# One-hot tables for the count matrix made for four node groups by one tensor-tensor comparison, and read by TensorE with a stride

### What does this kernel compute?

```python
h = relu(layernorm(x) * gamma + beta)                     # layer 0's input
summed = segment_sum(h[src], dst, n)                      # in every layer
deg = segment_sum(ones, dst, n)
agg = summed / maximum(deg, 1.0)[:, None]
out = agg @ W_l.T + b_l + h @ W_r.T
...
x = layernorm(x + layer0(x))
x = layernorm(x + layer3(relu(layer2(relu(layer1(x))))))
```

### What was edited?

Both tables of four consecutive groups are made by one instruction each. The tables get the group as their innermost dimension (`[P, 196, 4]` and `[P, 128, 4]`), the iota is stored four times over, and the comparison takes a second tensor, the four columns of keys broadcast along the width, in place of a scalar. TensorE reads one group of a table with a step of four f16 elements, weights and moving operand alike. The ring holds two tables of four groups (it was four of one); TensorE waits once in four groups, and VectorE writes a table once the group four before its first has been counted. To make room, `ones` and two rows of `vec` move to memory of the first phase (one more DMA and one more small instruction or two there), and the chunks' one-hot tables compare with a packed copy of the iota, `places`.

```diff
--- before.py
+++ after.py
@@ -39,7 +39,8 @@
 PT = 7
 WL = 2 * KH * D
 W_BATCH = 4
-HOTS = 4
+HB = 4
+RING = 2
 assert GP * GC == NG and NT % PT == 0 and 2 * KW <= 512 and GW * GP >= NS * SG
 assert NS * 2 - 1 == DT and NT - DT == NS - 1 and NS % 2 == 1
 
@@ -74,10 +75,9 @@
     def __init__(self, mem):
         self.ident = mem.sb("ident", [P, P])
         self.ident16 = mem.sb("ident16", [P, P], F16)
-        self.ones = mem.sb("ones", [P, P])
         self.eps = mem.sb("eps", [P, 1])
-        self.iota = mem.sb("iota", [P, KW], F16)
-        self.vec = mem.sb("vec", [P, 6, D])
+        self.iota = mem.sb("iota", [P, KW, HB], F16)
+        self.vec = mem.sb("vec", [P, 4, D])
         self.key_t = mem.sb("key_t", [P, GW * GP], F16)
         self.lo_t = mem.sb("lo_t", [P, GW * GP], F16)
         self.chunk_src = mem.sb("chunk_src", [P, CC * GP], I32)
@@ -111,9 +111,11 @@
         self.w_dram = nc.dram_tensor("w_dram", (P, LAYERS, 2 * WL), F16, kind="Internal").ap()
         self.h_out = sem("h_out")
         sb, sem, ps = part.sb, part.sem, part.ps
+        shared.ones = sb("p_ones", [P, P])
         self.unscale = sb("p_unscale", [P, LAYERS])
         self.after = sb("p_after", [P, LAYERS])
         self.bound = sb("p_bound", [P, LAYERS])
+        self.affine = sb("p_affine", [P, 2, D])
         self.vec_abs = sb("p_vec_abs", [P, 6 * D])
         self.vec_max = sb("p_vec_max", [P, 6])
         self.stats = sb("p_stats", [P, PT, 6])
@@ -189,9 +191,11 @@
         dve.wait_ge(self.bound_in, 16)
         nc.vector.tensor_scalar(self.w_abs.bitcast(I32), self.w_all.rearrange("p l n -> p (l n)").bitcast(I32),
                                 0x7FFFFFFF, None, ALU.bitwise_and).then_inc(self.abs_done, 1)
-        self.link(dve, nc.vector.tensor_scalar(
-            self.vec_abs[:].bitcast(I32), vec[:].rearrange("p v d -> p (v d)").bitcast(I32), 0x7FFFFFFF, None,
-            ALU.bitwise_and))
+        for first, part in ((0, vec), (4 * D, self.affine)):
+            flat = part[:].rearrange("p v d -> p (v d)")
+            self.link(dve, nc.vector.tensor_scalar(
+                self.vec_abs[:, first:first + flat.shape[1]].bitcast(I32), flat.bitcast(I32), 0x7FFFFFFF, None,
+                ALU.bitwise_and))
         self.link(dve, nc.vector.tensor_reduce(self.vec_max[:], self.vec_abs[:].rearrange("p (v d) -> p v d", v=6),
                                                AX_X, ALU.max))
 
@@ -228,9 +232,11 @@
         link(nc.vector.tensor_scalar_mul(self.w_unscale[:], self.w_max[:], 2.0 ** -14))
         link(nc.vector.reciprocal(self.w_scale[:], self.w_unscale[:]))
         link(nc.vector.tensor_tensor(self.c_root[:], self.c_root[:], self.w_unscale[:], ALU.mult))
-        for row, factor in ((1, self.after[:, 1:2]), (2, self.after[:, 2:3]), (4, self.scale[:, 0:1]),
-                            (5, self.scale[:, 0:1])):
+        for row, factor in ((1, self.after[:, 1:2]), (2, self.after[:, 2:3])):
             link(nc.vector.tensor_scalar(vec[:, row, :], vec[:, row, :], factor, None, ALU.mult))
+        for row in range(2):
+            link(nc.vector.tensor_scalar(self.affine[:, row, :], self.affine[:, row, :], self.scale[:, 0:1], None,
+                                         ALU.mult))
 
     def split_weights(self, dve):
 
@@ -281,13 +287,13 @@
         last.then_inc(self.x_normed, 1)
 
     def pieces(self, dve, it):
-        nc, vec, xn = self.nc, self.sh.vec, self.x_norm[it % 2]
+        nc, affine, xn = self.nc, self.affine, self.x_norm[it % 2]
         hi, lo = (self.hp[:, 0, it * PT:(it + 1) * PT, part, :] for part in range(2))
         if it == W_BATCH:
             dve.wait_ge(self.w_out, 16)
         dve.wait_ge(self.x_normed, it + 1)
-        self.link(dve, nc.vector.tensor_tensor(xn, xn, vec[:, 4:5, :].to_broadcast([P, PT, D]), ALU.mult))
-        self.link(dve, nc.vector.tensor_tensor(xn, xn, vec[:, 5:6, :].to_broadcast([P, PT, D]), ALU.add))
+        self.link(dve, nc.vector.tensor_tensor(xn, xn, affine[:, 0:1, :].to_broadcast([P, PT, D]), ALU.mult))
+        self.link(dve, nc.vector.tensor_tensor(xn, xn, affine[:, 1:2, :].to_broadcast([P, PT, D]), ALU.add))
         self.link(dve, nc.vector.tensor_scalar_max(hi, xn, 0.0))
         nc.vector.scalar_tensor_tensor(out=lo, in0=xn, scalar=0.0, in1=hi, op0=ALU.max,
                                        op1=ALU.subtract).then_inc(self.x_pieces, 1)
@@ -366,7 +372,9 @@
                          ).then_inc(heads_in, 16)
             feat.load_weights(sp)
             sp.dma_start(sh.vec[:].rearrange("p v d -> p (v d)"),
-                         vectors.rearrange("p v d -> p (v d)")).then_inc(params_in, 16)
+                         vectors[:, 0:4, :].rearrange("p v d -> p (v d)")).then_inc(params_in, 16)
+            sp.dma_start(feat.affine[:].rearrange("p v d -> p (v d)"),
+                         vectors[:, 4:6, :].rearrange("p v d -> p (v d)")).then_inc(params_in, 16)
             for it in range(BATCHES):
                 feat.load(sp, it)
                 if it == W_BATCH - 1:
@@ -382,7 +390,7 @@
             nc.gpsimd.iota(first_dst[:], pattern=[[GD * GP, GC]], base=0, channel_multiplier=GD,
                            allow_small_or_imprecise_dtypes=True).then_inc(made, 1)
             nc.gpsimd.memset(sh.ident[:], 0.0).then_inc(made, 1)
-            nc.gpsimd.iota(sh.iota[:], pattern=[[1, KW]], base=0, channel_multiplier=0,
+            nc.gpsimd.iota(sh.iota[:], pattern=[[1, KW], [0, HB]], base=0, channel_multiplier=0,
                            allow_small_or_imprecise_dtypes=True).then_inc(made, 1)
             nc.gpsimd.memset(sh.ones[:], 1.0).then_inc(made, 1)
             nc.gpsimd.memset(sh.eps[:], EPS).then_inc(made, 1)
@@ -473,7 +481,7 @@
             link(nc.vector.tensor_scalar(row_f[:], row_f[:], -1.0, 0.0, ALU.add, ALU.max))
             link(nc.vector.tensor_tensor(row_f[:, GC:GC + CC], row_f[:, GC:GC + CC], plan_t[:, 1, :], ALU.add))
             nc.vector.tensor_copy(row_i[:], row_f[:]).then_inc(rows_ready, 1)
-            dve.wait_ge(params_in, 16)
+            dve.wait_ge(params_in, 32)
             feat.magnitudes(dve)
             feat.scales(dve, ps_t[6:8])
             batches(0, FIRST)
@@ -880,6 +888,11 @@
     body(Strip(layer, (NS - 1) // 2, 0))
 
 
+def ring(g):
+
+    return g // HB % RING
+
+
 def chunk_at(h):
 
     return range(-(-h * CH // CHUNKS_END), min(CH, -(-(h + 1) * CH // CHUNKS_END)))
@@ -924,8 +937,8 @@
         self.deg_dram = nc.dram_tensor("f_deg_dram", (NPAD,), F32, kind="Internal").ap()
         sb, ps, sem = mem.sb, mem.ps, mem.sem
         self.a_sb = sb("f_a", [P, 2, NT, SW], F16)
-        self.hot_key = sb("f_hot_key", [P, HOTS, KW], F16)
-        self.hot_lo = sb("f_hot_lo", [P, HOTS, P], F16)
+        self.hot_key = sb("f_hot_key", [P, RING, KW, HB], F16)
+        self.hot_lo = sb("f_hot_lo", [P, RING, P, HB], F16)
         self.w_dram = features.w_dram
         self.w = sb("f_w", [P, 2, 2, 2, KH, D], F16)
         self.sums = sb("f_sums", [P, KH, SW])
@@ -934,6 +947,7 @@
         self.msg = sb("f_msg", [P, CH, 2 * D], F16)
         self.hot_dst = sb("f_hot_dst", [P, sum(CHUNK_WIDTH)], F16)
         self.idx = sb("f_idx", [P, 2, CH], I32)
+        self.places = sb("f_places", [P, P], F16)
         self.pace = sb("f_pace", [P, 2])
         self.root_t = sb("f_root_t", [P, 2, KH, P], F16)
         self.y = sb("f_y", [P, D])
@@ -999,11 +1013,13 @@
         def count(strip, g):
 
             n = strip.s * SG + g
+            r = ring(g)
             if g % 2 == 0:
                 wait(pe, self.a_built, strip.s * (SG // 2) + g // 2 - 1)
-            pe.wait_ge(self.hot_done, 2 * n + 2)
+            if g % HB == 0:
+                pe.wait_ge(self.hot_done, strip.s * (2 * SG // HB) + 2 * (g // HB) + 2)
             nc.tensor.matmul(self.ps_build[:, g // 2 % 2, (g % 2) * KW:(g % 2 + 1) * KW],
-                             self.hot_lo[:, g % HOTS, :], self.hot_key[:, g % HOTS, :],
+                             self.hot_lo[:, r, :, g % HB], self.hot_key[:, r, :, g % HB],
                              start=True, stop=True).then_inc(self.counted, 1)
 
         def turn(strip, u):
@@ -1203,18 +1219,21 @@
 
         def hot(strip, g):
 
+            if g % HB:
+                return
             n = strip.s * SG + g
-            wait(dve, self.counted, n - HOTS + 1)
-            nc.vector.tensor_scalar(self.hot_key[:, g % HOTS, :], sh.iota[:, 0:KW], sh.key_t[:, bass.ds(n, 1)], None,
-                                    ALU.is_equal).then_inc(self.hot_done, 1)
-            nc.vector.tensor_scalar(self.hot_lo[:, g % HOTS, :], sh.iota[:, 0:P], sh.lo_t[:, bass.ds(n, 1)], None,
-                                    ALU.is_equal).then_inc(self.hot_done, 1)
+            r = ring(g)
+            wait(dve, self.counted, n - (RING - 1) * HB)
+            for hot_t, column, width in ((self.hot_key, sh.key_t, KW), (self.hot_lo, sh.lo_t, P)):
+                nc.vector.tensor_tensor(hot_t[:, r], sh.iota[:, 0:width, :],
```

(5 more changed lines are left out.)

### Where does the old version spend its time?

How to read it: one execution, slowest core, us unless ns; L and a number is a source line. 1 busy time by engine, 2 the same in 40 slices (tenths; PEclk the granted TensorE clock), 3 DMA queues, 4 the chain that set the end, 5 groups by cost and what they waited for, 6 DMA issues and landing times. The chain is left out here.

```text
span 2313.4 us, 66193 instructions
## 1 busy us (share of the span) xinstructions
PE 2049.6 (89%) x22544; PEld 1804.4 (78%) x22544; DVE 1246.9 (54%) x5030; ACT 553.2 (24%) x1138; POOL 1280.4 (55%) x1579
## 2 busy tenths in 40 slices
PE   1006998898889897999999999999999999999998
PEld 1003887777778776999999998999999989999997
DVE  6886998798889873333333332333333334444444
ACT  4124554454445441111111111111111111111111
POOL 3303354454445432776666637766666377666663
PEclk8556999999999997999999999999999999999999
DMA  3514545455454465666666656666666566666664
GB/s 130 169 64 110 189 160 179 158 167 185 143 205 152 142 235 196 213 226 215 213 213 213 211 177 234 226 220 217 218 221 219 186 234 238 229 225 226 227 227 138
DMA packets 140907, 448.33 MB, mean 194 GB/s; under 512 B 34880, under 2 KB 91328, under 8 KB 131760
## 3 DMA queue, kind: packets, MB, share of 16 engines
q1 hardware_dynamic: 81088, 283.70, 32.0%
q0 software_dynamic: 59632, 162.22, 23.8%
HBM read 350.56 MB, written 95.25 MB: 193 GB/s over the span
## 5 line engine op out<-in xcount | busy, mean ns | idle before, releaser
L1180 POOL DMA_INDIRECT f_msg<-h_dram,f_idx x1216 | 1163.1, 956 | 336.6 <-issue 305.0
L1087 PE MATMUL f_ps_agg<-f_a,hp 128*128 128x256 f16 (+1 forms) x8232 | 1072.4, 273 | 7.1 <-issue 3.3
L1087 PEld LDWEIGHTS f_ps_agg<-f_a,hp 128*128 128x128 f16 x8232 | 742.8, 99 | 78.6 <-issue 7.6
L1087 PE MATMUL f_ps_build<-f_a,hp 128*128 128x256 f16 (+1 forms) x5096 | 602.6, 269 | 0.0
L1087 PEld LDWEIGHTS f_ps_build<-f_a,hp 128*128 128x128 f16 x5096 | 454.1, 98 | 43.5
L1237 DVE SCALAR_TENSOR_TENSOR f_y<-f_ps_proj,f_c_sum,vec 128x256 f32<-128x256 f32 x196 | 94.5, 482 | 512.8 <-PE f_ps_proj L1036 512.2
L1052 PE MATMUL f_ps_gather<-f_hot_dst,f_msg 128*128 128x64 f16 (+1 forms) x4864 | 350.6, 195 | 21.5 <-DMA f_msg<-h_dram,f_idx 11.6
L1118 ACT ACTIVATE f_a<-f_ps_build 128x392 f16<-128x392 f32 x544 | 270.6, 497 | 365.0 <-PE f_ps_build L1005 353.0
L1052 PEld LDWEIGHTS f_ps_gather<-f_hot_dst,f_msg 128*128 128x128 f16 x4864 | 299.8, 99 | 48.6 <-issue 16.1
L1208 DVE TENSOR_SCALAR f_hot_key<-iota,key_t 128x196 f16<-128x196 f16 x1088 | 300.6, 277 | 53.1 <-PE f_ps_build L1005 35.3
L1210 DVE TENSOR_SCALAR f_hot_lo<-iota,lo_t 128x128 f16<-128x128 f16 x1088 | 291.3, 268 | 1.2 <-issue 1.1
(11 more groups left out here) (127 smaller groups left out, 1011.9 us busy)
## 6 DMA issues: line engine op xcount, KB each, us to landing
f_a<-f_a_dram SPq DMA_DIRECT2D x51, 3136.0 KB
f_a_dram<-f_a SPq DMA_DIRECT2D x17, 3136.0 KB, 10.8
f_msg<-h_dram,f_idx POOLq DMA_INDIRECT x1216
h_dram<-hp SPq DMA_DIRECT2D x147, 128.0 KB
hp<-in_x_dram SPq DMA_DIRECT2D x7, 896.0 KB, 5.5
h_dram<-hp SPq DMA_DIRECT2D x7, 896.0 KB
f_res<-in_x_dram SPq DMA_DIRECT2D x49, 128.0 KB
f_x_dram<-f_res SPq DMA_DIRECT2D x49, 128.0 KB
```

The source lines that it names most:

```text
L1087: last = nc.tensor.matmul(self.ps_sums(strip)[:, k, 0:width], self.hp[:, layer % 2, h, part, k * P:(k + 1) * P], self.a_sb[:, b, h, 0:widt ...
L1180: pool.indirect_dma_start(out=self.msg[:, j, :], out_offset=None, in_=self.h_dram[strip.layer], in_offset=bass.IndirectOffsetOnAxis(ap=sel ...
```

### What were the times without the change?

| | |
|---|---|
| time, 3 executions | median 2314.66 us (2311.8 to 2317.34) |
| profiled execution | span 2313.4 us; its own time is not among the listed ones |
| whole span | PE 89% busy, DVE 54%, ACT 24%, POOL 55% |
| 232 to 850 us (layer 0, tables being made) | PE 566.18 of 618 us busy, DVE 536.84 us, granted clock 0.96 |
| 1000 to 1246 us (layer 1) | PE 246.00 of 246 us busy, DVE 84.95 us, granted clock 1.00 |
| hot_lo tables (L1210), 128x128 f16 | 1088 instructions, 291.3 us, mean 268 ns |
| count products (L1005), 196 columns | 1088 instructions, 242.9 us, mean 259 ns |
| PE idle before counts, 180 to 860 us | 25.8 us until hot_lo (41 times), 18.9 us until hot_key, 17.9 us of it once, at the start |

### Did it help?

The edit hardly moved the run time (+0.48%).

The changed kernel takes 2324.83 us (median, 2322.6 to 2328.69), against 2314.29 us before; the ratio is 1.0048, 95% interval 1.0032 to 1.0064. It is slower, by a little: about 10.5 us, a change of under 2%.

What follows compares the result with a forecast made beforehand. The prediction took VectorE, 87% busy in layer 0, as what TensorE waits for. It summed 2315 - 60 (counts) - 4 (first strip's tables) + 1 (setup) = 2252 us and predicted 2256 us, range 2222 to 2322 us.

Steps and rivals of the forecast that it cites:

- the strongest way to the other side: TensorE's 8-byte-step read halves the column rate: 1088 counts cost 87 us more, about 2335 us; slower had 0.17.
- the rival: TensorE's 8-byte-step read of the counts: 0.08 us more each, 87 us, about 2335 us; slower had 0.17.
- VectorE's comparisons, 0.56 + 0.42 us for four groups: VectorE's tables in layer 0: 784 and 512 f16 elements at twice f32's rate take 1.0 us, against 2.2 us recorded.
- The 150 ns fixed and 1.05 ns an element: Cost of a VectorE two-tensor comparison in f32, from 422 ns for 256 elements and 691 ns for 512.
- the prediction's second rival: VectorE's f16 comparisons run at f32's rate: four groups cost about 1.6 us, time near 2310 us; no separate chance.
- 7 us were forecast: VectorE time given back in each strip of layer 0 by the cheaper tables, about 7 us.
- 60% of some 100 us: Layer 0's unexplained 6.7 us a strip, some 100 us in all, of which 60 us was taken as gain.
- 4 us at the first strip: Gain on the first strip's tables, which nothing covers: 4 us.
- VectorE's 87% share: VectorE, busy 87% of the layer 0 stretch, is what TensorE waits for, as every group needs two comparisons.
- loop stalls stay: Stalls of the loop were taken as unchanged, with no term in the sum.

### Why was the prediction wrong?

**The main cause.** The change made TensorE read the count's moving operand with a step of four f16 elements, 8 bytes. That raised the recorded matmul of 196 columns from 259 to 342 ns and the cost of one count in TensorE's queue by 0.09 us, and this ate the gain. With the same tables made by the same instructions but read packed (the counts are then of mixed groups, the work is the same), the kernel took 2256.14 us in place of 2324.83; with only the moving operand packed, 2261.39 us. So the step costs 68.7 us and the rest of the change gains 58.0 us on 2314.13 us.

**The forecast of 2256 us (2222 to 2322), faster with a chance of 0.76.** The time was 2324.83 us, slower by 0.48% (interval 0.32 to 0.64%), and just outside the range. The step that failed is the one in which the strided read went into the sum as free; it costs 68.7 us. It was named as the strongest way to the other side, with 87 us and 2335 us. A slower result had a chance of 0.17 and an unchanged one, which this is if less than 2% counts as none, 0.07. The mechanism and nearly the size were thus named, and the weight lay on the other case. The trace of the kernel before had no row to set the odds by: no matmul of its code reads its moving operand with a step.

**The price of the rival, 0.08 us a count, 87 us.** A count cost 0.09 us more, 1088 of them some 98 us, but only 68.7 us came into the time. Where the read is fast, TensorE waits 11.9 us for the counts' tables in the stretch from 232 to 850 us; where it is slow, it waits for none. It also stands shorter at the loop's turns and spends 7 us in place of 14 at half clock. Two costs on one path do not add when one of them fills the other's wait.

**VectorE's comparisons, 0.56 + 0.42 us for four groups if f16 goes at twice the f32 rate.** Right: 564 and 418 ns. The 150 ns fixed and 1.05 ns an element that two groups on the page before gave, with the rate doubled, held to a few ns, though neither of the two is a comparison and one of them writes f16. The doubling hangs on the innermost step: with the key broadcast along the innermost dimension (step 0) the same comparisons took 969 and 687 ns, which is the 1.05 ns an element again, and the kernel took 2328.99 us although TensorE read packed. That was the prediction's second rival, priced at near 2310 us: 1.66 us of comparisons for four groups were no draw with the old ones but 16 us slower than them. VectorE got back 8.4 us a strip in the changed kernel (35.2 to 26.7 us busy), where 7 us were forecast.

The Trainium skill, "VectorE: DVE Perf Modes", section "What auto-detection actually checks", says that a comparison of two tensors gets two elements a cycle if every tensor is 16-bit with a step of plus or minus 1. The traces agree: 564 ns for 784 elements with an innermost step of 1 in all three patterns, 969 ns with a step of 0 in one.

**The gain that was left once the read is packed, 60% of some 100 us, and 4 us at the first strip.** The size held: 58.0 us measured against 63. Its make-up did not, so that this was in part luck. The prediction read VectorE's 87% share as one steady wait, wrote that loop stalls stay and had no term for the clock, though the granted clock of 0.96 stood in the table of the profile before. In fact the strips are of two kinds: 37.5 us, and 45.6 us right after a turn of the loop. There VectorE stands still for about 2.4 and then 4.8 us for its own instructions, TensorE stops too, mostly for want of a table, and for 3 to 10 us after that its granted clock is 0.50: of the 8.1 us by which such a strip is longer, some 5 are idle time of TensorE and some 4 are work at half clock.

A kernel with the old scalar comparisons in a ring of eight tables in place of four took 2302.43 us, a gain of 12 us, and shortened the strips of the first kind to 36.2 us, nearly as short as the cheap tables read packed made them (36.0). The cheap tables' further 46 us came mostly from the six strips behind a turn, 44.6 down to 39.1 us. In the stretch from 232 to 850 us VectorE stood still at the turns for 19 us with 1319 instructions recorded there, where the ring of eight had 44.5 us with 2737; over the 15 strips of layer 0 TensorE was at half clock for 14 us in place of 44. The first strip, whose tables nothing covers, ended 6.6 us earlier than with the ring of eight and 5.7 us earlier than in the kernel before, against 4 us forecast.

**Where the change could have gone.** With two groups to an instruction TensorE steps by 4 bytes. Its count took 258 ns, VectorE's tables 2 x (353 + 283) ns for four groups, and the kernel, with its whole output, 2259.54 us: 2.4% faster than before (ratio 0.9765, 0.9746 to 0.9783). The idea of the change holds; of the widths tried, four groups were too many and two were not.

**What stays open.** Why the time behind a turn shrinks: by fewer VectorE instructions, or by more slack to make a halt good. With 272 slow comparisons of each kind, VectorE is as busy as before and a strip behind a turn is only 3.8 us longer than the others; with 544 fast ones of each kind it is 5.4 us longer, with the old 1088 it is 8.1. That speaks for the number, but no run changed the number alone. The weights' step of 8 bytes, 114 against 99 ns for the load, seems to cost little: with only the moving operand packed, the last strip that counts ended 0.9 us later than with both packed, in one execution of each.

### What carries over to other kernels?

When a layout is changed to please the engine that writes a tile, price the read on the other side too, above all for the moving operand of a matmul: here VectorE was busy for 139 us less in the stretch from 232 to 850 us, and some 98 us more for TensorE, which was nearly always busy, undid it. If the trace has no row for the new access pattern, its two outcomes are two forecasts, and the odds between them deserve no confidence; measure the pattern, or take the widest step that is measured to be free. And divide a stage by its strips before taking a mean: an engine that is busy 87% of a stage may cost its time in a few places, such as a loop's turn. A granted clock of 0.96 over a stage may be 44 us at half clock in such places, and it belongs in the sum.

### What did the runs show of the hardware?

- The moving operand of an f16 matmul with 196 columns: 256 ns packed, 258 ns with a step of 4 bytes, 342 ns with a step of 8 bytes. In the queue the last costs 0.09 us more for 196 columns that cost about 0.08 us, so the column rate is about halved. A weight load of 128 columns: 99, 100 and 114 ns.

The Trainium skill, "Advanced Engine Details and Errata", section "SBUF Cachelines", gives SBUF lines of 16 bytes and wants at least two hits on a line to absorb the memory's latency. A step of 8 bytes has two, one of 4 bytes has four; by that rule both would be free. The measurement decides otherwise: 4 bytes is free (258 ns), 8 bytes is not (342 ns).

- Over six turns of the loop, VectorE waits for its own instructions for 40 us (44.5 us in the ring of eight) with some 2700 instructions recorded from 232 to 850 us, and for 19 to 22 us with 1215 to 1803; the second, longer halt (about 4.8 us) is gone.
- After TensorE stood idle for 2.2 and 3.9 us in one turn, its granted clock was 0.50 from 612 to 614 us and 0.64 from 614 to 616 us, and four products of 256 columns took 1.04 us in place of 0.60. With one stop of 1.9 us and one of 0.9 us at the same turn, the changed kernel's clock stayed at 1.00.
